# New queue orders for five engines, and idle products ahead of TensorE's first work and between two layers

### Which function is being tuned?

```python
x = L0_attn_hidden_states
xn = _layernorm(x, axis=-1)
# 16 heads of 8; scores get a relative-position term q . dist_emb[clip(r - l, -64, 8)]
# ffn: two layer norms, a 128x128 mixing product, router, 8 experts 128 -> 512 -> 128 (silu), best 2 weighted
x = x + _L0_attn_ref(xn, ...) + _L0_ffn_ref(xn, ...)
xn = _layernorm(x, axis=-1)
# two attentions of 16 heads (one plain, one inside the ffn), layer norm, router, 8 experts (exact gelu), best 2, layer norm
x = x + _L1_attn_ref(xn, ...) + _L1_ffn_ref(xn, ...)
return x
```

### Which lines change?

The lists of TensorE, ScalarE, VectorE and GpSimd are put in another order; SyncE's is as before. TensorE's list gets `fill.10` as its first word and `fill.2` behind the first transpose, then `fill.2`, `fill.1`, `fill.4` and `fill.5` between the two layers. The products of the first two fills are now 512 columns wide instead of 128, and those between the layers are products of the identity, written to the last quarter of `down_bank`. TensorE also waits for the cleared `shift` tile before its first word. In the lists below only the parts that matter are shown: the start and the stretch between the layers for TensorE, the start for VectorE.

```diff
     "tensor": """
-        turn_x.0 q.0 k.0 turn_n1.0 k.1 q.1 spread.0 spread.1 mix.0 spread.2 spread.3 v.0 scores.0 scores.1
-        turn_x.1 scores.2 v.1 turn_max.0 scores.3 q.2 subtract.0 q.3 scores.4 turn_max.1 scores.5 turn_hid.0 subtract.1
...
-        turn_values.8 values.9 score.6 score.7 values.10 turn_x.3 turn_values.9 score.8 score.9 qk.4 turn_values.10
-        values.11 score.10 score.11 turn_values.11 values.12 turn_ao.2 score.12 score.13 o.2 turn_values.12 values.13
-        qk.5 values.14 score.14 score.15 turn_values.13 turn_hid.2 turn_values.14 logits.2 up.32 values.15 most.16
-        most.17 v.4 up.33 most.18 turn_values.15 most.19 up.34 turn_ao.3 up.35 most.20 most.21 o.3 up.36 down.32
...
+        fill.10 turn_x.0 fill.2 q.0 v.0 k.0 turn_n1.0 k.1 q.1 spread.0 spread.1 spread.2 spread.3 mix.0 scores.0
+        scores.1 spread.4 scores.2 scores.3 turn_max.0 spread.5 turn_max.1 spread.6 subtract.0 subtract.1 spread.7
+        scores.4 scores.5 turn_x.1 scores.6 scores.7 turn_hid.0 values.0 k.2 turn_max.2 up.0 turn_values.0 up.1
+        subtract.2 logits.0 up.2 turn_max.3 scores.8 v.1 up.3 subtract.3 scores.9 up.4 turn_n1.1 values.1 turn_max.4
+        up.5 mix.1 scores.10 down.0 q.2 subtract.4 scores.11 down.1 down.2 up.6 turn_max.5 scores.12 up.7 scores.13
+        turn_hid.1 down.3 q.3 down.4 down.5 down.6 down.7 turn_max.6 spread.8 up.8 subtract.5 spread.9 turn_values.1
...
+        turn_values.8 values.9 score.6 score.7 values.10 turn_x.3 turn_values.9 score.8 score.9
+        values.11 v.4 turn_values.10 fill.2 turn_values.11 values.12 turn_ao.2 score.10 score.11 turn_values.12 o.2
+        fill.1 score.12 qk.4 score.13 values.13 score.14 score.15 turn_hid.2 values.14 turn_values.13 logits.2
+        turn_values.14 up.32 v.5 values.15 fill.4 up.33 turn_values.15 qk.5 fill.5 most.16 most.17 up.34 down.32 most.18
+        turn_ao.3 up.35 o.3 most.19 down.33 most.20 most.21 up.36 down.34 most.22 down.35 up.37 most.23 turn_gates.2
...
     "vector": """
-        var_x.0 norm_x.0 var_n1.0 norm_n1.0 bias0.0 q_low.0 k_low.0 var_x.1 mask_spread.0 mask_spread.1 add_mix.0
-        k_low.1 mask_spread.2 mask_spread.3 take_v.0 norm_x.1 q_low.1 partial_max.0 partial_max.1 var_n1.1 minus_max.0
...
+        var_x.0 norm_x.0 var_n1.0 norm_n1.0 bias0.0 take_v.0 q_low.0 k_low.0 var_x.1 mask_spread.0 mask_spread.1
+        mask_spread.2 mask_spread.3 add_mix.0 q_low.1 partial_max.0 partial_max.1 mask_spread.4 partial_max.2
...
             def fill(count, bank):
 
                 for _ in range(count):
-                    pe.matmul(bank, ones[:, :], ones[:, :], start=True, stop=True)
+                    pe.matmul(bank, ones[:, :], shift[:, 1, :, :].rearrange("p a b -> p (a b)"), start=True, stop=True)
...
             pe.wait_ge(ones_ready, 1)
+            pe.wait_ge(shift_ready, 1)
...
                 if what == "fill":
                     if ("scores", 3) not in begun:
-                        fill(i, score[1][:, 512:512 + P])
+                        fill(i, score[1][:, 512:1024])
+                    elif ("up", 0) not in begun:
+                        pe.wait_ge(k_split.sem, k_split.at(0, 2))
+                        fill(i, up_bank[:, :])
                     else:
-                        pe.wait_ge(k_split.sem, k_split.at(0, 2))
-                        fill(i, up_bank[:, 0:P])
+                        free_down_bank()
+                        for _ in range(i):
+                            pe.matmul(down_bank[:, 3 * P:], eye, eye, start=True, stop=True)
```

More of the change, by code:

```diff
@@ L86 @@
     "tensor": """
-        turn_x.0 q.0 k.0 turn_n1.0 k.1 q.1 spread.0 spread.1 mix.0 spread.2 spread.3 v.0 scores.0 scores.1
-        turn_x.1 scores.2 v.1 turn_max.0 scores.3 q.2 subtract.0 q.3 scores.4 turn_max.1 scores.5 turn_hid.0 subtract.1
-        logits.0 up.0 turn_max.2 k.2 scores.6 up.1 values.0 up.2 scores.7 spread.4 up.3 down.0 down.1 up.4 spread.5
-        subtract.2 down.2 spread.6 up.5 turn_max.3 down.3 spread.7 up.6 turn_values.0 subtract.3 scores.8 up.7 scores.9
-        scores.10 up.8 turn_max.4 k.3 values.1 up.9 turn_values.1 subtract.4 spread.8 scores.11 down.4 spread.9 down.5
@@ L92 @@
[L92 to L101, removed]
@@ L102 @@
-        down.23 down.24 down.25 most.10 most.11 up.28 down.26 most.12 down.27 score.0 up.29 score.1 most.13 up.30
-        most.14 most.15 values.8 up.31 down.28 score.2 score.3 down.29 down.30 turn_most.3 down.31 score.4 score.5
-        turn_values.8 values.9 score.6 score.7 values.10 turn_x.3 turn_values.9 score.8 score.9 qk.4 turn_values.10
-        values.11 score.10 score.11 turn_values.11 values.12 turn_ao.2 score.12 score.13 o.2 turn_values.12 values.13
-        qk.5 values.14 score.14 score.15 turn_values.13 turn_hid.2 turn_values.14 logits.2 up.32 values.15 most.16
@@ new lines @@
+        up.9 spread.10 scores.14 subtract.6 scores.15 spread.11 up.10 down.8 down.9 scores.16 turn_max.7 scores.17 k.3
+        up.11 turn_max.8 subtract.7 values.2 spread.12 scores.18 turn_values.2 values.3 subtract.8 scores.19
+        turn_values.3 spread.13 scores.20 scores.21 turn_ao.0 turn_max.9 down.10 spread.14 down.11 turn_max.10 up.12 o.0
+        subtract.9 up.13 spread.15 subtract.10 scores.22 scores.23 scores.24 turn_gates.0 turn_max.11 up.14 b2.0 down.12
+        subtract.11 down.13 up.15 scores.25 scores.26 scores.27 turn_max.12 up.16 down.14 down.15 subtract.12
@@ new lines @@
+        turn_max.13 up.17 logits.1 values.4 up.18 subtract.13 scores.28 turn_x.2 turn_values.4 scores.29 qk.2 up.19
+        scores.30 scores.31 up.20 turn_max.14 qk.3 values.5 up.21 turn_max.15 values.6 subtract.14 turn_values.5 up.22
+        v.2 turn_values.6 subtract.15 up.23 v.3 most.0 most.1 values.7 down.16 down.17 most.2 most.3 turn_gates.1 up.24
+        down.18 down.19 most.4 most.5 up.25 down.20 down.21 up.26 most.6 most.7 down.22 down.23 down.24 most.8 down.25
+        most.9 turn_most.2 up.27 most.10 b2.1 up.28 most.11 score.0 up.29 down.26 most.12 most.13 up.30 turn_values.7
@@ new lines @@
+        down.27 score.1 up.31 most.14 most.15 values.8 turn_ao.1 down.28 down.29 o.1 score.2 score.3 down.30 turn_most.3
+        down.31 score.4 score.5 turn_values.8 values.9 score.6 score.7 values.10 turn_x.3 turn_values.9 score.8 score.9
+        values.11 v.4 turn_values.10 fill.2 turn_values.11 values.12 turn_ao.2 score.10 score.11 turn_values.12 o.2
+        fill.1 score.12 qk.4 score.13 values.13 score.14 score.15 turn_hid.2 values.14 turn_values.13 logits.2
+        turn_values.14 up.32 v.5 values.15 fill.4 up.33 turn_values.15 qk.5 fill.5 most.16 most.17 up.34 down.32 most.18
@@ new lines @@
+        turn_ao.3 up.35 o.3 most.19 down.33 most.20 most.21 up.36 down.34 most.22 down.35 up.37 most.23 turn_gates.2
+        up.38 most.24 most.25 b2.2 up.39 down.36 most.26 most.27 down.37 up.40 down.38 most.28 most.29 up.41 turn_most.4
+        down.39 up.42 most.30 most.31 down.40 up.43 score.16 down.41 down.42 turn_most.5 score.17 down.43 score.18
+        score.19 values.16 score.20 score.21 turn_values.16 values.17 score.22 score.23 values.18 turn_values.17
+        score.24 score.25 turn_values.18 values.19 score.26 score.27 turn_values.19 values.20 turn_ao.4 score.28
@@ L117 @@
+        score.29 o.4 turn_values.20 values.21 score.30 score.31 turn_values.21 values.22 turn_hid.3 up.44 up.45 logits.3
+        turn_values.22 up.46 up.47 up.48 up.49 up.50 up.51 down.44 down.45 up.52 up.53 down.46 down.47 up.54 values.23
+        up.55 down.48 down.49 up.56 down.50 down.51 down.52 down.53 down.54 down.55 turn_gates.3 up.57 b2.3 up.58
+        down.56 up.59 down.57 up.60 up.61 up.62 up.63 turn_values.23 down.58 down.59 down.60 down.61 down.62 down.63
+        turn_ao.5 o.5
     """,
@@ L118 @@
     "scalar": """
[L119 to L137, removed]
+        copy_wq.0 take_x.0 high_q.0 high_k.0 take_n1.0 high_k.1 high_q.1 exp.0 exp.1 take_x.1 take_hid.0 take_values.0
@@ new lines @@
+        high_k.2 hidden.0 tanh.0 hidden.1 exp.2 tanh.1 router_exp.0 hidden.2 tanh.2 hidden.3 exp.3 tanh.3 hidden.4
+        take_n1.1 take_values.1 tanh.4 high_q.2 exp.4 hidden.5 tanh.5 hidden.6 tanh.6 hidden.7 tanh.7 take_hid.1
+        high_q.3 hidden.8 exp.5 tanh.8 hidden.9 tanh.9 exp.6 hidden.10 tanh.10 high_k.3 hidden.11 exp.7 tanh.11
+        take_values.2 take_values.3 exp.8 take_ao.0 hidden.12 tanh.12 exp.9 hidden.13 exp.10 tanh.13 take_gates.0
+        hidden.14 tanh.14 exp.11 hidden.15 tanh.15 hidden.16 tanh.16 hidden.17 tanh.17 router_exp.1 exp.12 take_values.4
@@ new lines @@
+        exp.13 hidden.18 take_x.2 tanh.18 high.2 hidden.19 tanh.19 hidden.20 tanh.20 high.3 take_values.5 hidden.21
+        tanh.21 take_values.6 exp.14 hidden.22 take_v.2 tanh.22 exp.15 hidden.23 tanh.23 take_values.7 take_gates.1
+        hidden.24 tanh.24 hidden.25 tanh.25 hidden.26 tanh.26 take_most.2 hidden.27 tanh.27 hidden.28 tanh.28 exp.16
```

(61 more changed lines are left out.)

### What does the profiler show before the change?

The page is one execution under the profiler, slowest core; times in us unless marked ns, Lnnn a source line. Parts: engine busy times, 40 slices in busy tenths (PEclk is TensorE's granted clock), DMA queues, the critical chain, the costliest instruction groups (busy, mean ns, idle before and its releaser), DMA issues.

```text
span 282.3 us, 6203 instructions; the slowest of 8 cores (278.3 to 282.3 us)
## 1 busy us (share of the span) xinstructions
PE 253.6 (90%) x2344; PEld 214.0 (76%) x2344; DVE 192.9 (68%) x474; ACT 158.1 (56%) x309; POOL 61.2 (22%) x70
## 2 busy tenths in 40 slices
PE   0849599899999999999999999879999999999991
PEld 0639478689799978877888777556878767899891
DVE  3688879878787888989899863684688314434324
ACT  2500356673543554668364889782435799992350
POOL 6682323112362553241000020400000003000000
PEclk9977799999999999999999999985999999999998
DMA  6999990000000000131300001540000000000000
GB/s 150 265 308 226 296 277 19 3 0 2 2 2 0 2 0 2 77 113 63 117 11 19 2 19 77 183 120 0 1 20 1 21 2 2 0 2 19 3 0 19
DMA packets 13516, 17.27 MB, mean 61 GB/s; under 512 B 2016, under 2 KB 8560, under 8 KB 13488
## 3 DMA queue, kind: packets, MB, share of 16 engines
q1 hardware_dynamic: 12688, 16.50, 20.0%
q10 hardware_dynamic: 800, 0.39, 0.6%
HBM read 14.00 MB, written 2.36 MB: 58 GB/s over the span
## 4 chain that ended last, share of the span: by engine, by line
PE 70%; DVE 15%; ACT 6%; issue 5%; POOL 1%; DMA 1%; DVEq 1%; ACTq 0%; POOLq 0%
PE up_bank L1064 14%; PE value_bank L1083 9%; PE down_bank L1083 9%; PE score L1064 6%; PE score L915 5%; PE small L847 4%; PE score L1016 3%; PE value_bank L982 3%; PE score L902 2%; PE score L956 2%; PE value_bank L975 2%; DVE hT L1389 2%; PE score L1030 2%; PE small L839 2%; DVE pm L1270 2%
## 5 line engine op out<-in xcount | busy, mean ns | idle before, releaser
L592 ACT ACTIVATE probs<-score 128x1024 f32<-128x1024 f32 x48 | 47.6, 1024 | 12.1 <-PE score L956 8.7
L1064 PE MATMUL up_bank<-hidT,w 128*128 128x256 f32 x176 | 50.1, 409 | 2.4 <-ACT hT L569 2.0
L1310 DVE TENSOR_REDUCE most<-score 128x4 f32<-128x1024 f32 x32 | 38.1, 1221 | 4.0 <-PE score L1016 2.7
L714 POOL TENSOR_TENSOR rstd<-ve,half 128x2 f32<-128x2 f32 x12 | 8.5, 710 | 148.0 <-DVE ve L1210 147.9
L567 ACT ACTIVATE half_up<-up_bank,half_b 128x256 f32<-128x256 f32 x64 | 26.8, 472 | 22.0 <-PE up_bank L1064 21.8
L1064 PEld LDWEIGHTS up_bank<-hidT,w 128*128 128x128 f32 x176 | 31.7, 199 | 8.7 <-ACT hT L569 2.8
L1083 PE MATMUL value_bank<-w,hT 128*128 128x128 f32 x256 | 33.1, 276 | 1.2 <-DVE hT L1389 1.2
L1083 PE MATMUL down_bank<-w,hT 128*128 128x128 f32 x256 | 33.3, 279 | 0.0
L1083 PEld LDWEIGHTS value_bank<-w,hT 128*128 128x128 f32 x256 | 31.2, 192 | 2.4 <-DVE hT L1389 1.6
L1083 PEld LDWEIGHTS down_bank<-w,hT 128*128 128x128 f32 x256 | 31.7, 195 | 1.5 <-issue 0.4
L1389 DVE SCALAR_TENSOR_TENSOR hT<-tanh_up,half_up 128x512 f32<-128x512 f32 x32 | 26.1, 822 | 4.2 <-ACT tanh_up L575 3.0
(11 more groups left out here) (170 smaller groups left out, 396.5 us busy)
## 6 DMA issues: line engine op xcount, KB each, us to landing
w<-in_L_ffn_w SPq DMA_DIRECT2D x2, 1024.0 KB, 10.7
w<-in_L_ffn_We SPq DMA_DIRECT2D x2, 1024.0 KB, 10.5
by_head<-halves SPq DMA_DIRECT2D x4, 512.0 KB, 3.4
ks<-by_head SPq DMA_DIRECT2D x12, 128.0 KB, 3.1
qs<-by_head SPq DMA_DIRECT2D x12, 128.0 KB, 2.9
qs<-mostT SPq DMA_DIRECT2D x4, 128.0 KB, 2.6
rows<-in_rows SPq DMA_DIRECT2D x1, 448.0 KB, 4.4
rows<-in_rows SPq DMA_DIRECT2D x1, 320.0 KB, 5.3
```

The costliest lines, as they stand in the source:

```text
L592: act.activation(probs[:, x % KEPT, :], src[:, :], ACT.Exp, scale=SCALE).then_inc(probs_ready.sem, 1)
L1064: last = pe.matmul(hidden_bank(i)[:, (ft % 2) * L:(ft % 2 + 1) * L], w1[:, layer_of(f), e, ft * P:(ft + 1) * P], hidT[:, f % B, :], start= ...
L1310: v.tensor_reduce(most[:, att % 2, :, PAIR * jp:PAIR * jp + PAIR, g].rearrange("p t e -> p e t"), score_of(("most", m)).rearrange("p (e t ...
```

### What were the times without the change?

| | before |
|---|---|
| time, median of 3 runs | 284.73 us (284.15 to 285.58) |
| profiled execution: its time, span of the slowest core | 284.13 us, 282.3 us |
| TensorE products, weight loads | busy 253.6 us (90%), 214.0 us (76%) |
| VectorE, ScalarE, GpSimd | busy 192.9 us (68%), 158.1 us (56%), 61.2 us (22%) |
| chain that ended last | TensorE 70%, VectorE 15%, ScalarE 6%, issue 5% |
| granted TensorE clock, mean over the span of each core | 0.961 to 0.985 |

### What did the forecast say?

TensorE, busy for 90% of the span, was taken to bound the kernel. Idles 3.5 + hand-over clock 2.1 + start clock 1.0 - idle products 1.0 - new waits 1.5 = about 4 us off 284.73: 280.7 us, range 276 to 285.5.

### What happened to the run time?

Run time went down by 0.96%.

The medians of 20 runs each are 282.84 us for the changed kernel and 285.73 us for the kernel before in the same comparison (284.73 us were the three runs that the forecast started from); the ratio is 0.9904, 95% interval 0.9878 to 0.9930. The profiled execution took 283.64 us, its slowest core a span of 281.8 us (282.3 before). Averaged over the eight cores of the profiled execution the span went from 280.4 to 278.4 us.

What follows compares the result with a forecast made beforehand.

Steps and rivals of the forecast that it cites:

- The second wait should go nearly whole: First layer: TensorE's 3.08 us idle ahead of the fourth query projection nearly vanishes, as query projections 2 and 3 move far back.
- About 1 us is won: First layer: the 2.43 us wait ahead of the mixing product mostly stays; starting the scores with less in front wins about 1 us.
- 3.5 of waits: Estimated gain of 3.5 us from shorter TensorE idles ahead of the mixing product and the fourth query projection in the first layer.
- 1.0 of clock: Start of the kernel: half speed near 15 us probably stays despite the ten wide idle products; perhaps 1 us won.
- 1.5 of new waits: Long reordered middle: new waits may take 1.5 us, counted against the gain.
- The hand-over term: Between the layers: idle products fill gaps and may hold the clock; half of 4.3 us lost clock counted, 2.1 us gain.
- The twelve small ones at the hand-over: Idle products between the layers stand in TensorE's queue whether or not it would have waited; cost about 1 us.
- The forecast way to a slower kernel: Middle: new orders put in some 7 us of waits while the clock still falls; about 288 us; slower by over 0.5%: 0.16.

### Why was the prediction right in direction and its gain over a third too large?

Forecast were 4.0 us off 284.73 us, to 280.7 us. Measured were 282.84 us against 285.73 us in the same comparison, a gain of 1.0% where 1.4% was forecast. The sum came near by luck: most of its terms missed, and the misses partly cancelled.

**The main cause is the new order of the first layer**, up to the turn of the second sequence's tokens in layer two. With the new lists up to that place, the old ones behind, and no idle product anywhere, the kernel takes 0.9930 of the time before (0.9901 to 0.9958), and the place is reached at 167.4 us instead of 170.2 (times of places are means of the eight cores of one profiled execution). With only the lists behind that place new, idle products included, the ratio is 0.9999 (0.9969 to 1.0028). What the order saves there is mostly waiting: up to the turn TensorE does the same products in both, and without any idle product it stands for 16.8 us instead of 18.9 and is busy for 150.6 us instead of 151.3, the latter with less lost clock.

**"The second wait should go nearly whole" failed.** The 3.08 us that TensorE stood ahead of the fourth query projection were counted as the projection's. With that projection alone moved back, a wait of 2.65 us for a maximum by VectorE took their place and the kernel took 1.0067 of the time before. VectorE's queue made the wait, not the product that stood in it. From the first scores to that turn, TensorE's idle time fell by only 0.6 us in the changed kernel (6.9 to 6.35).

Part of what held VectorE there is a slow step. The second sequence's norm (two instructions) took 2.14 to 2.65 us on every core before and in both kernels with a single edit, ending 0.1 us after a multiplication on GpSimd that ran beside it. Core 0 before, VectorE and GpSimd:

```profile
27.77 2.16 DVE L1217 TENSOR_SCALAR n<-xn,mv,rstd 128x128 f32<-128x128 f32 x2
```

```profile
27.95 1.89 POOL L740 TENSOR_TENSOR qm<-qs,const 128x1024 fp32r<-128x1024 f32 x1
```

In the changed kernel GpSimd does nothing beside this norm, which takes 0.60 us on every core; on core 5:

```profile
40.84 0.60 DVE L1223 TENSOR_SCALAR n<-xn,mv,rstd 128x128 f32<-128x128 f32 x2
```

So the new order also takes some 1.5 to 2 us off VectorE's queue. No run changes this alone, so how much of the gain it is isn't shown.

**"About 1 us is won" at the start was too small, and holds only with the rest.** The first scores start 2.5 us earlier, since VectorE masks the four spread products one behind the other instead of putting a sum and a key remainder between. With that edit alone the scores start at 19.7 us instead of 21.8, yet the kernel takes 1.0067 of the time before: TensorE stands for 9.3 us instead of 6.9 behind them, in new waits for VectorE ahead of the same query projection, whose own wait stays 3.1 us. The changed kernel keeps the time. Its lists also put the second sequence's steps behind the first sequence's scores; the two late query projections run at 53.48 and 62.90 us. That this is what keeps it is read from the lists and the traces; no run shows it by itself. Between 26 and 38 us on the slowest core of each kernel, first before, then after (length, busy time of PE, PEld, DVE, ACT and POOL with their counts, then the granted clock, DMA share and GB/s):

```profile
26.00:38.00 12.00, 8.30 (x44) 6.61 (x41) 9.85 (x25) 3.03 (x6) 5.34 (x5) 0.86 0.92 245
```

```profile
26.00:38.00 12.00, 9.40 (x80) 7.88 (x81) 11.17 (x30) 3.09 (x5) 6.09 (x6) 0.86 0.77 210
```

VectorE is busy for 11.17 of 12 us instead of 9.85, and TensorE for 9.40 us instead of 8.30, at the same mean clock (the counts, 80 and 44, tell less, since 32 of the 80 are one step of short products). Which of the many moves are needed for it wasn't taken apart further. Up to the turn in layer two the forecast's terms add up to 3.0 us: 3.5 of waits and 1.0 of clock, less 1.5 of new waits. Measured were 3.5 us, 2.5 ahead of the first scores and 1.0 behind them; that the two are close is luck.

**The hand-over term had the wrong sign.** Half of 4.3 us of lost clock was to come back between the two layers. The clock did hold: it fell in 1 of 24 cores over the three profiled kernels with the new hand-over and its idle products, and in 31 of 40 over the five with the old one. Most of this is the order's and not the idle products': with the new hand-over and without them the clock fell in 2 of 8 cores. The Trainium skill, "TensorE: Matmul & The Clock Gate", section "Part 1: The HAM clock gate (the "warmup" mystery)", says that the gate which watches TensorE's activity passes either half or all of the clock's pulses, by how busy the engine has been recently; the trace agrees, with 0.50 over whole stretches behind idle gaps and 1.00 over others.

Lost clock was not always lost time, though: in the kernel before, three cores that lost 1.9 us of clock there needed 64.6 us from the turn of the tokens to that of the second sequence's expert input, the four that lost none 64.4 to 64.6. Only the core that lost 5.5 us was late, with 68.2 us. And the stretch between these two places grew from 65.0 to 66.7 us on the mean of the cores; without the idle products it is 66.4 us, so it is the new order there that costs. By the traces it starts work later: TensorE's first products for the maxima of the last attention start 20.8 us behind the turn of the tokens instead of 15.9, and ScalarE's exponentials at 49.0 instead of 45.8 us, behind an expert's activation that stands ahead of them in ScalarE's list and is reached later. ScalarE on core 1 after (the table load and the exponential that wait for it), then before:

```profile
211.19 0.84 ACT L570 ACTIVATE hT<-up_bank,b 128x256 f32<-128x256 f32 x2 [1.56 <-PE up_bank L1065]
212.05 1.28 ACT L580 ACT_TABLE_LOAD   x1
...
213.45 1.01 ACT L593 ACTIVATE probs<-score 128x1024 f32<-128x1024 f32 x1
```

```profile
216.90 1.92 ACT L592 ACTIVATE probs<-score 128x1024 f32<-128x1024 f32 x2
```

On this core the turn was at 165.4 us, so the exponentials start 48.1 us behind it, where the kernel before had 45.3 us on the same core (turn at 171.6 us). They end 65.8 us behind the turn instead of 64.4, and the stretch ends with them. A core whose clock holds needs 65.8 to 67.7 us for the stretch with the new hand-over and its idle products instead of 64.4 to 64.8, a core whose clock fell furthest needed 68.2; so next to nothing is left for the slowest core, which sets the time.

**The idle products were mis-sized, and it did no harm.** The twelve small ones at the hand-over were put at about 1 us; they take 3.6 us of TensorE's time. Left out, they shorten the stretch by 0.2 us and leave the ratio at 0.9892 (0.9813 to 0.9971): they stand mostly in waits. The twelve wide ones at the start were credited with perhaps 1 us of clock; left out, the ratio is 0.9895 (0.9846 to 0.9943), so they gave nothing that shows.

**The middle was charged with 1.5 us that didn't come.** New waits did appear (1.90 us for a maximum at 27.89 us), but the stretch from the first scores to the turn in layer two got shorter, from 148.5 to 147.4 us. The forecast way to a slower kernel, 7 us of new waits, isn't seen.

### What carries over to other kernels?

A wait in an in-order queue belongs to whatever the releasing engine did before, so ask what that engine works on in the meantime, and whether a step of it takes longer there than elsewhere; here taking the waiting step away only handed the wait to the next one, and an early start was worth only what the steps behind it could use. Before paying for a held clock, see what a fallen one costs: where the time is that of the slowest of several cores, count separately what the cores lose whose clock held anyway. Cut two orders at places with the same work ahead of them; the gain and its give-back then stand apart.

### What did the runs show of the hardware that was not expected?

The idle products at the start came with more lost clock, not less. Up to the turn of the second sequence's tokens in layer two the three profiled kernels of the new order with them lost 4.1, 4.5 and 4.5 us (stretch x (1 - clock), mean of eight cores), the two without them 2.1 and 2.5 us. On core 4, where it shows most, without them and then with them (busy time of PE, PEld, DVE, ACT and POOL, granted clock, DMA share, GB/s):

```profile
8.00:20.00 12.00, 9.08 (x32) 6.84 (x33) 8.05 (x19) 3.81 (x9) 7.62 (x11) 1.00 0.94 258
20.00:28.00 8.00, 5.38 (x40) 4.48 (x39) 7.29 (x14) 0.00 (x0) 5.27 (x5) 1.00 0.93 265
```

```profile
8.00:20.00 12.00, 7.94 (x40) 6.17 (x40) 9.99 (x23) 3.92 (x9) 8.98 (x11) 0.88 1.01 298
20.00:28.00 8.00, 5.72 (x33) 5.34 (x32) 5.55 (x10) 0.00 (x0) 4.23 (x5) 0.71 1.00 227
```

Why isn't shown; that turn came at 166.7 to 167.7 us with them and at 167.4 to 167.6 us without.

The score products of layer two are of 32 rows (32*128 in the view, where most products are 128*128). In the timeline of core 5 after, at a granted clock of 1.00, one step of four takes as long as two adjacent steps of eight:

```profile
199.92 0.50 PE L1017 MATMUL score<-ks,qs 32*128 32x256 f32 x4
...
207.54 0.51 PE L1017 MATMUL score<-ks,qs 32*128 32x256 f32 x8
```

By these rows a step that another product parts from its partner costs some 0.5 us more, as an estimate. The Trainium skill, "TensorEngine Tiling (Array Packing)", section "Key Properties", says that different tiles of the array can work in parallel; the trace agrees, with 0.51 us for eight products against 0.50 us for four.
